# A reordered opening and reordered scan blocks in a fused linear-attention and feed-forward kernel

## The edit

First, the loads: ScalarE's queue takes two parts of the modulation weight, the projection weight comes in three transfers, and the mixer's up and down weights have a semaphore each. Second, the opening: the first chunk's k, q and v are read from PSUM banks where they were copied to SBUF before, and denominators of all chunks are written to PSUM; the second chunk's h is transposed into the banks `up_ps`; products take both matmuls on the high part of the activation before those on the low part; short dummy matmuls are placed at three points; GpSimd no longer does normalisations or low parts of y, and its residuals come later. Third, the scan blocks: in blocks 2 and 4 the factors are computed at tile 0 instead of tile 2, v is projected within the scan block, and a scan's steps are spread over tiles 0 to 5 (2 to 6 in block 0). The diff, cut to its core:

```diff
+EARLY = {True: (0, 2, 3, 4, 5), False: (0, 4)}
...
-            sp.dma_start(wmod[:, :, D:2 * D], wmod_d[:, :, D:2 * D]).then_inc(wmod_in[0], 16)
             for t in range(0, TT, 2):
                 sp.dma_start(tok[:, 0, t:t + 2], tok_v[:, 0, t:t + 2]).then_inc(tok_first_in[t // 2], 16)
-            sp.dma_start(wmod[:, :, 0:D], wmod_d[:, :, 0:D]).then_inc(wmod_in[1], 16)
-            sp.dma_start(wqkv_raw[:, :, :, :], wqkv_d).then_inc(wqkv_in, 16)
-            sp.dma_start(wmod[:, :, 2 * D:3 * D], wmod_d[:, :, 2 * D:3 * D]).then_inc(wmod_in[2], 16)
+            for part in range(3):
+                sp.dma_start(wqkv_raw[:, part], wqkv_d[:, part]).then_inc(wqkv_in[part], 16)
+                if part == 0:
+                    sp.dma_start(wmod[:, 2], wmod_d[:, 2]).then_inc(wmod_in[2], 16)
+            sp.dma_start(up_raw[MIX][:, 0:2], wmix_up_d[:, 0:2]).then_inc(up_first_in, 16)
             sp.dma_start(tok[:, 1], tok_v[:, 1]).then_inc(tok_in[1], 16)
-            for js, done in ((slice(0, 2), w_first_in), (slice(2, J), w_in[MIX])):
-                sp.dma_start(up_raw[MIX][:, js], wmix_up_d[:, js]).then_inc(done, 16)
-                sp.dma_start(down_raw[MIX][:, js], wmix_out_d[:, js]).then_inc(done, 16)
-                if js.start == 0:
-                    sp.dma_start(wmod[:, :, 3 * D:6 * D], wmod_d[:, :, 3 * D:6 * D]).then_inc(wmod_in[3], 16)
+            sp.dma_start(down_raw[MIX][:, 0:2], wmix_out_d[:, 0:2]).then_inc(down_first_in, 16)
+            sp.dma_start(up_raw[MIX][:, 2:J], wmix_up_d[:, 2:J]).then_inc(up_rest_in, 16)
+            sp.dma_start(down_raw[MIX][:, 2:J], wmix_out_d[:, 2:J]).then_inc(down_rest_in, 16)
+            sp.dma_start(wmod[:, 3:6], wmod_d[:, 3:6]).then_inc(wmod_in[3], 16)
...
+            act.dma_start(wmod[:, 1], wmod_d[:, 1]).then_inc(wmod_in[0], 16)
+            act.dma_start(wmod[:, 0], wmod_d[:, 0]).then_inc(wmod_in[1], 16)
...
+            def keep_warm(bank, times):
+                for _ in range(times):
+                    nc.tensor.matmul(bank[:, 0:P], ones[:, :], ones[:, :], start=True, stop=True)
...
+            def first_transposes_of_h1():
+                pe.wait_ge(hs_ok, 3)
+                for f in range(KD):
+                    pe.wait_ge(kn_ok[f], 1)
+                    for t in range(TT):
+                        last = nc.tensor.transpose(up_ps[f][:, t * P:(t + 1) * P], hs_tok[:, t, f * P:(f + 1) * P], ident[:, :])
+                    last.then_inc(h1_full, 1)
...
+            def products(bank, part, f, hi_ok=None, lo_ok=None):
+                cols_f = slice(f * P, (f + 1) * P)
+                for k in range(KD):
+                    if hi_ok is not None:
+                        pe.wait_ge(h_hi_ok, hi_ok + k)
+                    nc.tensor.matmul(bank[:, :], wqkv_hi[:, part, k, cols_f], h_hi[:, k, :], start=k == 0, stop=False)
+                    nc.tensor.matmul(bank[:, :], wqkv_lo[:, part, k, cols_f], h_hi[:, k, :], start=False, stop=False)
+                for k in range(KD):
+                    if lo_ok is not None:
+                        pe.wait_ge(*lo_ok(k))
+                    last = nc.tensor.matmul(bank[:, :], wqkv_hi[:, part, k, cols_f], h_lo[:, k, :], start=False, stop=k == KD - 1)
+                return last
...
+            def project_v(c):
+                for f in range(KD):
+                    pe.wait_ge((kn_ok, qn_ok)[f][KD - 1], c + 1)
+                    products(v_bank(c, f), PARTS.index("v"), f).then_inc(v_full, 1)
...
-            modulation(1, 0, gate_ps[1])
+            modulation(1, 0, gate_ps[1], plus_one=True)
             modulation(0, 1, gate_ps[0])
             modulation(2, 2, up_ps[1])
+            keep_warm(out_ps[0], 6)
+            pe.wait_ge(h_sum_ok, 1)
+            keep_warm(out_ps[0], 4)
             pe.wait_ge(ident_ok, 1)
             transit_h(0)
-            project("k", 0)
-            project("q", 0, [0])
-            sum_first_k()
-            project("q", 0, [1])
-            project("v", 0, [0])
-            sum_first_q()
-            project("v", 0, [1])
+            keep_warm(out_ps[0], 4)
+            project_first("k", 0)
+            project_first("k", 1)
+            sum_first(0, sq_k0, sq_k0_ok, out_ps[0])
+            project_first("q", 0)
+            project_first("v", 0)
+            project_first("q", 1)
+            pe.wait_ge(h_ok, 2 * TT)
+            sum_first(1, sq_q0, sq_q0_ok, gate_ps[0])
+            project_first("v", 1)
+            pe.wait_ge(wmod_in[3], 16)
+            pe.wait_ge(mod_kept, 1)
             modulation_column(3)
-            transit_h(1)
             modulation_column(4)
-            modulation(5, 3, up_ps[1], D)
+            modulation(5, 3, gate_ps[1])
+            first_transposes_of_h1()
             project("k", 1)
             project("q", 1)
             pe.wait_ge(ones_ok, 1)
-            pe.wait_ge(mod_ok, 1)
             pe.wait_ge(col_sb_ok, 1)
             pe.wait_ge(gate_raw_ok, 1)
             for t in range(NB * J):
                 b, j = divmod(t, J)
                 hidden_tile(t)
+                if b in SCAN_IN and j == (2 if b == 0 else 0):
+                    sums(SCAN_IN[b])
                 if t >= LAG:
                     down_tile(t - LAG)
-                if b == 0:
-                    if j == 1:
-                        project("v", 1)
-                    if j == 2:
-                        sums(1)
+                if b in SCAN_IN:
+                    if j == (3 if b == 0 else 1):
+                        project_v(SCAN_IN[b])
                 elif j == 0 and b - 1 in SCAN_IN and b > 1:
                     transit_x(BLOCKS[b - 2][1])
                 elif b in PROJECT_IN:
                     c = PROJECT_IN[b]
                     if j == 4:
                         transit_h(c)
+                    if j == 5 and BLOCKS[b - 1][0] == MIX:
+                        transit_x(BLOCKS[b - 1][1])
                     if j in (5, 6):
                         project("kq"[j - 5], c)
-                    if j == 6 and BLOCKS[b - 1][0] == MIX:
-                        transit_x(BLOCKS[b - 1][1])
-                    if j == 7:
-                        project("v", c)
-                elif b in SCAN_IN:
-                    if j == 1:
-                        sums(SCAN_IN[b])
...
+            def norm(what, c, f):
+                dve.wait_ge(rk_ok if what == "k" else rq_ok, c + 1)
+                dst, done = (k_fm, kn_ok) if what == "k" else (q_fm, qn_ok)
+                if c == 0:
+                    src, r = (up_ps[f], sq_k0[:, 0, :]) if what == "k" else (tr_ps[f], sq_q0[:, 0, :])
+                    nc.vector.tensor_tensor(dst[:, f, :], src[:, :], r, ALU.mult).then_inc(done[f], 1)
+                else:
+                    r = tr_ps["kq".index(what)]
+                    nc.vector.tensor_tensor(dst[:, f, :], dst[:, f, :], r[:, :], ALU.mult).then_inc(done[f], 1)
+            def sum_of_squares(what, c):
+                n = "kq".index(what)
+                sq, hi, lo = squares(what, c)[:, 0, :], ss_hi[c][n], ss_lo[c][n]
+                bank = (out_ps if early(what, c) else tr_ps)[1]
+                dve.wait_ge(sq_ok[n], c)
+                link(nc.vector.tensor_tensor(bank[:, :], bank[:, :], sq, ALU.add))
+                link(nc.vector.tensor_scalar(hi[:, :], bank[:, :], 1.0, 0.0, ALU.mult, ALU.add))
+                nc.vector.tensor_tensor(lo[:, :], bank[:, :], hi[:, :].bitcast(f32), ALU.subtract).then_inc(taken(what, c, 1)[0], 1)
+            def weigh(c, f):
+                n = KD * c + f + 1
+                dve.wait_ge(w_ok, n)
+                dve.wait_ge(v_full, n)
+                nc.vector.scalar_tensor_tensor(out=v_fm[:, f, :], in0=v_bank(c, f)[:, :], scalar=-1.0, in1=k_fm[:, f, :],
+                                               op0=ALU.mult, op1=ALU.mult).then_inc(v_used, 1)
+                dve.wait_ge(v_used, n)
                 link(nc.vector.tensor_tensor_scan(k_fm[:, f, :], one_col[:, :].to_broadcast([P, CH]), k_fm[:, f, :],
                                                   carry[:, 0, f:f + 1], ALU.mult, ALU.add))
+                later(nc.vector.tensor_copy(carry[:, 0, f:f + 1], k_fm[:, f, CH - 1:CH]))
+            def numerator(c, f):
                 link(nc.vector.tensor_tensor_scan(v_fm[:, f, :], one_col[:, :].to_broadcast([P, CH]), v_fm[:, f, :],
                                                   carry[:, 1, f:f + 1], ALU.mult, ALU.add))
-                later(nc.vector.tensor_copy(carry[:, 0, f:f + 1], k_fm[:, f, CH - 1:CH]))
-                later(nc.vector.tensor_copy(carry[:, 1, f:f + 1], v_fm[:, f, CH - 1:CH]))
+                nc.vector.tensor_copy(carry[:, 1, f:f + 1], v_fm[:, f, CH - 1:CH]).then_inc(num_ok, 1)
             def denominator(c, f):
                 dve.wait_ge(e_ok, KD * c + f + 1)
-                nc.vector.scalar_tensor_tensor(out=q_fm[:, f, :], in0=q_fm[:, f, :], scalar=1.0, in1=k_fm[:, f, :],
+                if c == 0 and f == 0:
+                    dve.wait_ge(sum_free, 2)
```

(173 more changed lines are left out.)

422 lines of the change are left out of this document (217 added, 205 removed).

## The program it belongs to

```python
def rms(x):
    return x * rsqrt(mean(x * x, axis=-1, keepdims=True) + EPS)

def attn(x, w_qkv, w_swiglu, w_out):
    q, k, v = split(rms(x) @ w_qkv.T, 3, axis=-1)
    q, k = rms(q), rms(k)
    w = exp(k)
    y = sigmoid(q) * (cumsum(w * v, axis=1) / (cumsum(w, axis=1) + 1e-06))
    u, g = split(y @ w_swiglu.T, 2, axis=-1)
    return x + u * silu(g) @ w_out.T

def ffn(x, w_gate, w_up, w_down):
    return (silu(x @ w_gate.T) * (x @ w_up.T)) @ w_down.T

mod = (silu(c) @ wmod).reshape(1, 6, 1, -1)
sa, ca, ga, sb, cb, gb = (mod[:, n] for n in range(6))
ga = (2 * (ga >= 0) - 1) * maximum(abs(ga), 0.25)   # gb alike
h = layernorm(x) * (1 + ca) + sa
x = x + ga * attn(h, w_qkv, w_swiglu, w_out)
h = layernorm(x) * (1 + cb) + sb
x = x + gb * ffn(h, w_gate, w_up, w_down)
```

## Where the time went without the edit

| what | value |
|---|---|
| median of 3 runs (lowest, highest) | 381.63 us (377.72, 383.51) |
| the profiled execution, its time | 377.83 us |
| span of its trace | 376.0 us |
| TensorE busy | 333.4 us (89%) |
| VectorE busy | 219.9 us (58%) |
| ScalarE busy | 185.7 us (49%) |
| GpSimd busy | 145.9 us (39%) |
| mean granted TensorE clock | 0.973 |

### Its profile

The page is one execution under the profiler, slowest core; times in us unless marked ns, Lnnn a source line. Parts: engine busy times, 40 slices in busy tenths (PEclk is TensorE's granted clock), DMA queues, the critical chain, the costliest instruction groups (busy, mean ns, idle before and its releaser), DMA issues.

```text
span 376.0 us, 4808 instructions
## 1 busy us (share of the span) xinstructions
PE 333.4 (89%) x1794; PEld 284.9 (76%) x1794; DVE 219.9 (58%) x371; ACT 185.7 (49%) x343; POOL 145.9 (39%) x130
## 2 busy tenths in 40 slices
PE   2697088967999999978989999969999999999996
PEld 1375067756888878867878888858888888888885
DVE  3588986999665333499962322599452337234332
ACT  3757159967465663676362433676252222242321
POOL 0358998574858977115366150316000001000000
PEclk9999579998999999999999999998999999999999
DMA  6993000000000000000010000000010000000001
GB/s 204 404 419 118 0 0 2 0 2 0 1 2 1 3 0 2 0 0 0 2 58 0 0 3 0 3 0 0 2 56 0 2 0 2 0 3 31 25 2 56
DMA packets 6711, 13.15 MB, mean 35 GB/s; under 512 B 544, under 2 KB 5408, under 8 KB 6176
## 3 DMA queue, kind: packets, MB, share of 16 engines
q1 hardware_dynamic: 6688, 12.85, 9.3%
HBM read 10.75 MB, written 2.10 MB: 34 GB/s over the span
## 4 chain that ended last, share of the span: by engine, by line
PE 68%; DVE 18%; ACT 8%; issue 2%; DMA 2%; SPq 1%; POOL 0%; DVEq 0%
PE up_ps L385 7%; PE out_ps L404 7%; PE gate_ps L385 7%; PE out_ps L406 7%; PE out_ps L405 6%; PE gate_ps L386 6%; PE up_ps L387 6%; PE up_ps L386 6%; PE gate_ps L387 6%; DVE k_fm L771 4%; DVE v_fm L773 3%; PE tr_ps L347 2%; DVE v_fm L769 2%; PE tr_ps L349 2%; PE tr_ps L348 2%
## 5 line engine op out<-in xcount | busy, mean ns | idle before, releaser
L826 DVE TENSOR_TENSOR up_ps<-up_ps,silu 128x512 f32<-128x512 f32 x64 | 44.6, 696 | 73.6 <-PE up_ps L387 73.5
L600 ACT ACTIVATE hid_hi<-up_ps 128x512 fp32r<-128x512 f32 x64 | 38.2, 597 | 62.2 <-DVE up_ps L826 62.1
L831 DVE TENSOR_TENSOR hid_lo<-up_ps,hid_hi 128x512 fp32r<-128x512 f32 x64 | 43.8, 685 | 42.6 <-ACT hid_hi L600 42.6
L594 ACT ACTIVATE silu<-gate_ps 128x512 f32<-128x512 f32 x64 | 38.3, 599 | 55.4 <-PE gate_ps L387 55.3
L404 PE MATMUL out_ps<-mix_down_hi,hid_hi 128*128 128x256 f32 x128 | 36.4, 284 | 1.4 <-DVE tok L806 1.4
L406 PE MATMUL out_ps<-ffn_down_hi,hid_lo 128*128 128x256 f32 x128 | 36.5, 285 | 0.0
L405 PE MATMUL out_ps<-ffn_down_lo,hid_hi 128*128 128x256 f32 x128 | 36.5, 285 | 0.0
L404 PE MATMUL out_ps<-ffn_down_hi,hid_hi 128*128 128x256 f32 x128 | 36.4, 284 | 0.0
L405 PE MATMUL out_ps<-mix_down_lo,hid_hi 128*128 128x256 f32 x128 | 36.3, 284 | 0.0
L406 PE MATMUL out_ps<-mix_down_hi,hid_lo 128*128 128x256 f32 x128 | 36.3, 284 | 0.0
L385 PE MATMUL up_ps<-x_hi,ffn_up_hi 128*128 128x512 f32 x64 | 25.5, 398 | 6.5 <-DVE hid_lo L831 6.5
(11 more groups left out here) (176 smaller groups left out, 849.8 us busy)
## 6 DMA issues: line engine op xcount, KB each, us to landing
ffn_up_raw<-wffn_up SPq DMA_DIRECT2D x2, 1024.0 KB, 16.3
out<-tok SPq DMA_DIRECT2D x8, 256.0 KB, 2.3
tok<-x SPq DMA_DIRECT2D x3, 512.0 KB, 20.3
mix_up_raw<-wmix_up SPq DMA_DIRECT2D x1, 1536.0 KB, 12.0
ffn_down_raw<-wffn_down SPq DMA_DIRECT2D x1, 1024.0 KB, 19.5
wmod<-wmod SPq DMA_DIRECT2D x3, 256.0 KB, 5.9
wqkv_raw<-wqkv SPq DMA_DIRECT2D x1, 768.0 KB, 7.2
wmod<-wmod SPq DMA_DIRECT2D x1, 768.0 KB, 9.2
```

What stands on the lines that cost most here:

```text
L594: nc.scalar.activation(silu[:, t % 2, :], gate_ps[t % 2][:, :], ACT.Silu).then_inc(silu_ok, 1)
L600: nc.scalar.activation(hid_hi[:, t % HS_SLOTS, :], up_ps[t % 2][:, :], ACT.Copy).then_inc(hid_hi_ok, 1)
L826: nc.vector.tensor_tensor(up_ps[t % 2][:, :], up_ps[t % 2][:, :], silu[:, t % 2, :], ALU.mult).then_inc(hid_ok, 1)
L831: nc.vector.tensor_tensor(hid_lo[:, s, :], up_ps[t % 2][:, :], hid_hi[:, s, :].bitcast(f32), ALU.subtract).then_inc(hid_lo_ok, 1)
```

## Measured

Change in run time: -3.1%.

The kernel after takes 367.46 us (median of 4 runs, 366.38 to 368.05) beside 379.68 us for the kernel before (4 runs, 377.39 to 383.51): a ratio of 0.9689 with a 95% interval of 0.9631 to 0.9747, that is 3.1% faster. The profiled execution took 367.74 us; its span is 365.9 us beside 376.0 us. The two medians are 12.2 us apart and the two profiled executions 10.1, because the profiled one of before is among the faster ones of that kernel.

What follows compares the result with a forecast made beforehand. It took TensorE as the bound once hidden tiles run, and VectorE's chain before them. Opening 8 us, scan blocks 7 and clock 1 summed to 16, from 381.63 to 366; uncounted opening idle time made it 364 us, range 353 to 375.

Steps and rivals of the forecast that it cites:

- A second load queue: Opening: a second queue for loads, so the second modulation part need not arrive only at 8.84 us; estimated 2 us.
- GpSimd out of the first chunk's slow scan: Opening: GpSimd's residuals and normalisations leave the first scan, where one scan took 3.25 us instead of 1.31; about 2 us.
- 4 us from its neighbours and the reordering: Opening: 4 us from the slow scan's neighbours and from taking q, k, v copies and the h_lo wait out of VectorE's order.
- 7 of the 11.4 us: Scan blocks: VectorE's long run cut into pieces between tiles, hid_lo ahead of most, saves 7 of TensorE's 11.4 us of waits.
- A warmer clock: First chunk's projections: a warmer clock gives 1 us; the dummy matmuls lie in waits and cost nothing.
- The way to the other side: VectorE's added work and late down weights stall TensorE 5 us more per scan block, opening gains only 8: 389 us.

## Review

### Why the prediction was right in the total, and wrong in most of its terms

The forecast was 364 us with a range of 353 to 375 us; 367.5 us were measured, 3.1% faster. The forecast took 17.6 us off the 381.63 us of before; between the medians of the comparison it was 12.2 us. The main cause of the measured outcome is the opening: hidden tiles start at 41.1 instead of 57.4 us, 16.3 us earlier, and block 0 adds 4.5 us. About 10 us come back in block 1 (net of 2.8 us of v's matmuls, moved from it to block 2). The gain that was looked for in the later scan blocks (2 and 4) did not come. The forecast's terms one by one:

- A second load queue, 2 us: mis-sized, nothing in the time. With both loads back on one queue the kernel took 367.8 us. VectorE's second scan started 0.5 us later, but hidden tiles no later (40.4 us), since TensorE's products ahead of them ran at a granted clock of 1.00 there and of 0.74 in the kernel after. TensorE then waits only 0.31 us for the second modulation part, which it takes up at 7.57 us. That run keeps the weight's new layout in memory; the layout wasn't undone.
- GpSimd out of the first chunk's slow scan, "about 2 us": mis-sized. In the kernel before with nothing but GpSimd's work moved out of the stretch up to y, hidden tiles started 5.8 us earlier, and the stretch from the first scan to them fell from 24.7 to 17.7 us (16.8 us in the kernel after). In the kernel after with one of the two residuals put back, they started 4.0 us later, 2.9 us of it through VectorE and 1.1 through a lower granted clock behind it, and the kernel took 369.9 us; the scans took 3.43 and 1.96 us instead of 1.28 and 1.27 us. The forecast had counted one operation (3.25 less 1.31 us); VectorE's weighing of v, its second scan, the Newton step of the division and the low part of y, all beside GpSimd, were lengthened as well.
- "4 us from its neighbours and the reordering": also too small. What is left of the 16.3 us, about 9, falls to the new order, the copies left out and the earlier products together, and 8.4 of it lie ahead of the first scan (24.32 instead of 32.67 us). This is a remainder; the single pieces among it, other than the second load queue and the dummy matmuls (about 0.5 us each at VectorE's second scan), weren't tried one by one, so its cause is argued and not shown. From the traces, the first product of k starts 3.5 us earlier (15.24 instead of 18.72 us): 1.8 us of that are there already at the transposes of h (13.53 instead of 15.32 us), and the rest lies between them and the products, which no longer wait for h_lo (the low part of h) before their first matmuls.
- 7 of the 11.4 us that TensorE waited in the scan blocks for hid_lo, the low part of a hidden tile, which frees its PSUM bank: this step failed. Block 0, whose wait of 4.9 us is gone, gained 4.5 us, but scan blocks 2 and 4 got 1.1 and 0.3 us longer, net of v. The long run of VectorE was cut up, but its last piece (y_lo and the token statistics) was put between tile 5's product and tile 5's hid_lo; the wait moved there and stayed 2.5 us long in each block (3.1 us before). With the statistics and the normalisation of x moved one tile on, and nothing else, the two waits were 0.8 us each, the granted clock of both blocks was 1.00 instead of 0.96, and the kernel took 362.6 us, 4.9 us less.
- A warmer clock, 1 us, with dummies that cost nothing: without the 14 dummies the granted clock of the first projections was 0.82 to 0.84 instead of 1.00 and hidden tiles started 0.9 us later, but the kernel took 367.8 us, which can't be told from 367.5 us.
- Not in the forecast at all: GpSimd's residual and feed-forward low parts in block 1, which the change moved there from the opening and from later in the block, collide with eight VectorE operations on token-major tiles (tokens on the partitions), which take 11.5 us. With GpSimd held back until they were done, they took 2.5 us and the kernel 360.4 us, 7.0 us less. That is the larger part of the 10 us that block 1 gives back; of the rest, 2.1 us lie in its first tile (6.3 us instead of 4.2 us), which runs at a granted clock of 0.73 of full speed behind a wait of 2.6 us for y of the second chunk.
- The way to the other side, 5 us more in each scan block from VectorE's added work and down weights held until y_lo: it didn't come. The scan blocks grew by 1.1 and 0.3 us, and TensorE's list of waits names none for the low parts of the down weights.

So the bound (VectorE's chain in the opening) and the direction were right, and that the total came close is luck, because errors offset each other. The forecast had 9 us for the opening with its clock and 7 us for the scan blocks, 16 us in all. Measured on the spans, the opening gave 16.3 us and scan blocks 0, 2 and 4 gave 3.1 us (4.5 less 1.1 less 0.3), blocks 5 to 7 another 0.9 us, and block 1 took back 10.0 us: 10.1 us in all, within the rounding of v's matmuls.

The Trainium skill, page "SBUF — State Buffer", section "Who interferes with whom", says that VectorE and GpSimd share one pair of SBUF ports, that an operation of VectorE with two SBUF inputs, or in a two-port mode, and one of GpSimd that reads SBUF exclude each other, and that whichever comes first holds the pair for its whole length. The traces agree: with the residual put back in the opening, a scan that starts 0.01 us behind a GpSimd operation of 2.35 us takes 3.43 us, close to the sum of 2.35 and its own 1.28 us, and the operation of 128x512 twice that takes one of its inputs from PSUM takes 1.28 us with GpSimd busy or not.

### What to carry to other kernels

Work that goes from one engine's critical stretch to a later one needs a place there too: moving GpSimd's work out of the opening won 6 us in the kernel before and lost all of it in the next block, and in the kernel after it lost 7 us in block 1 until it was placed behind VectorE's token-major operations. Where a queue of work is cut into pieces between tiles, look at what stands between a tile's product and the operation that frees its bank, for a wait that is only moved is still there (1.8 us of statistics there, in each of two blocks, cost 4.9 us in all, of which the lower granted clock behind the wait was a part: 0.96 instead of 1.00). Count every operation that a busy neighbour lengthens, and not only the longest one.

### What the runs showed of the hardware that was not expected

Plain operations with one large SBUF input suffer beside GpSimd as well: VectorE's 128x256 subtract-and-multiply and its scaling took 1.38 and 1.13 us for four alone, and 5.20 and 6.31 us for four beside GpSimd's low parts and residual. The four of 5.20 us took 1.3 us each, as long as one GpSimd operation beside them (eight in 10.25 us). Token statistics took 1.40 us for four whether GpSimd worked or not. And it goes the other way round too: four GpSimd operations in the timeline of the kernel before:

```profile
30.98 3.27 POOL L990 TENSOR_SCALAR hs_tok<-h_tok,h_rms 128x256 f32<-128x256 f32 x4 [1.75 <-ACT h_rms L515]
```

The same four in the kernel after:

```profile
26.93 1.95 POOL L1130 TENSOR_SCALAR hs_tok<-h_tok,h_rms 128x256 f32<-128x256 f32 x4 [2.18 <-ACT h_rms L569]
```

In the kernel before, VectorE's scan of 1.31 us starts at 32.67 us, in the middle of them, and takes no longer than alone, and they take 1.32 us longer than in the kernel after: this fits GpSimd standing still for the length of the scan, but no run was made to test it.
